# A ring of nine slots for the upper image halves, the third corner packed ahead of the halo's issue, and the halo split two statistics later

## The chip, the cores and the metric

The kernel runs on one core of a Trainium2 chip. The metric is device microseconds of one execution, from arrays in the chip's memory to the output in that memory. Of the kernel before, three timed runs are known (1153.64, 1157.33 and 1157.41 us, median 1157.33) and one profiled execution of 1150.73 us.

## The reference

```python
def _gn(v, G=16, eps=1e-5):   # 16 groups of 2 channels, mean and variance over the group's 2*256*256 values
    ...
# x: (16, 32, 256, 256), f32
# layer 0: spectral convolution
x_ft = jnp.fft.fft2(_gn(x)); x_sub = x_ft[:, :, :16, :16]
out_sub = jnp.einsum('bimn,iomn->bomn', x_sub, w_real + 1j * w_imag)
x = x + ifft2(out_sub placed in zeros).real
# layer 1: 3x3 convolution, done by 512x512 transforms
sp = ifft2(einsum('bihw,oihw->bohw', fft2(pad(_gn(x))), fft2(pad(weight)))).real
out = sp[:, :, 128:384, 128:384] + bias
x = x + out
```

The crop starts at 128 of a linear convolution of size 258, so only the corner of the image from row 126 and column 126 on meets the convolution; its result lands in the upper left 130 x 130 of the output, and elsewhere the layer adds the bias alone.

## The kernel before, in words

A sample is 32 channels of 256 x 256, 8 MB in f32. It is held in on-chip memory as two halves of 128 image rows (the partition is the row): t=0 is the upper half, t=1 the lower one, each 32 channels x 256 columns. Two such buffers, `img[0]` and `img[1]` (line 58), are used in turn for even and odd samples. A half moves in four quarters of 8 channels (1 MB each), in the order q = 3, 2, 1, 0 (`QS`).

Each engine has its order written out by hand; semaphores count events. In step n, the following goes on.

TensorE (lines 380 to 521) transforms the quarters of sample n over the rows (L393), turns the column sums (L406), and in between turns the corner of the *previous* sample, nine pieces in all (`corner_turn`, L373), each four blocks of four columns. A corner turn v reads a tile `pk` into which the corner piece was packed: pieces 0 and 1 by ScalarE (L551), pieces 2 to 8 by GpSimd (`pack`, L674). ScalarE normalises the turned piece and rounds it to f16 (L571, L574); GpSimd takes the f16 remainder (`low_half`, L705). From the third quarter on, TensorE puts pieces of the previous sample's 3 x 3 convolution in between (`conv_piece`, L359), 53 pieces in 9 units; units 0 to 4 have all 32 channels, units 5 to 8 have half of them. The first piece needs the *halo*: the last two image rows of the upper half, which go as two more columns beside the lower half in `gn`. GpSimd issues its DMA (L734) when the x1 adds of the sample are done; VectorE normalises and splits it (`halo_split`, L802 to L809), in the run of statistics of the next sample, before the first statistic of the third quarter.

VectorE computes 32 statistics of sample n (L841), then the moments (L846 to L850). TensorE sums these over the partitions (L417) and VectorE goes on to the variance, the scaled spectrum and `xdiag`; the mixing (L445), the turn back (L454) and the inverse transforms (L472, L495) follow on TensorE. The spectral result is added to the image in blocks of 2 channels x 256 columns, 20 by VectorE from the accumulation banks (L976) and 12 by ScalarE's copy and GpSimd's add (L644, L727): the *x1 adds*. VectorE also adds the convolution units to the upper half of the previous sample (`conv_add`, L795), unit 0 within the last statistics, unit 1 behind the variance, 2 to 4 behind `xdiag`, 5 to 8 between the x1 adds.

SyncE issues the large DMAs of `turn_over(n)` (lines 277 to 309): the lower quarters of sample n-1 are stored (L284) and the two edge rows copied (L288); then, when the corner is packed and each quarter is stored, the lower quarters of sample n+1 are fetched (L265) into the same place; then, when 7 convolution units are added, the upper quarters 3 and 2 are stored (L302) and, each after its store has landed, fetched anew; when all 9 are added, the same with 1 and 0; last the edge rows (L309). So every wait in this list also holds back what stands behind it.

## Time and profile before

| | us |
|---|---|
| median of three timed runs | 1157.33 |
| profiled execution | 1150.73 |
| its span | 1148.9 |
| TensorE matmuls busy | 999.5 (87%) |
| VectorE busy | 837.9 (73%) |
| GpSimd busy | 547.4 (48%) |
| ScalarE busy | 533.3 (46%) |
| moved by DMA | 274.95 MB, mean 239 GB/s |

The span is the time from the first to the last instruction of the program. Busy shares are means over stages of different kinds: a sample takes some 68 us, in which the statistics and corner turns fill about 24 us and the mixing, the inverse transforms and the x1 adds the rest. In a timeline row stand the start and the length in us, the engine, the source line, the operation, the tiles it writes and reads, their shape, the number of instructions merged, and in brackets the idle time ahead and what ended it.

### The profile page before, as it was taken

To read this page: it belongs to the slowest core of one execution; us is meant where nothing else is said; L and a number is where in the kernel's file an instruction comes from. 1 tells how busy PE (TensorE), PEld (TensorE's weight loads), DVE (VectorE), ACT (ScalarE), POOL (GpSimd) and SP (SyncE) were. 2 spreads that over 40 slices of the span, in tenths; PEclk is the share of its full clock that TensorE was granted. 3 is DMA by queue.
4 is the path that set the end of the run, shared out by engine and by line. 5 is a ranking of instruction groups with operands and counts; after the bars stand their busy time and mean duration, and the time that the engine had idled before them with its cause. 6 is when DMAs were issued, how large, how long until landed. Compare 5 with 4: busy or idle time off the path is not lost. (4 is left out here: it accounts for less than half of the span.)

```text
span 1148.9 us, 32893 instructions
## 1 busy us (share of the span) xinstructions
PE 999.5 (87%) x14038; PEld 712.8 (62%) x14038; DVE 837.9 (73%) x1939; ACT 533.3 (46%) x933; POOL 547.4 (48%) x530
## 2 busy tenths in 40 slices
PE   3578989899898988989899898989989798998976
PEld 0325748576584856748485674847657485765756
DVE  5669696877958778595877869587795968779541
ACT  2236363544636354372535536354463635446341
POOL 3646281734718164381725528173462716447271
PEclk9659999999999999999999999999999999999989
DMA  9926296795949779494985959689595967959075
GB/s 323 348 92 190 80 335 204 260 299 163 316 157 317 264 223 314 150 348 150 301 290 174 306 169 344 193 262 313 171 311 162 339 219 234 314 180 309 32 257 159
DMA packets 271792, 274.95 MB, mean 239 GB/s; under 512 B 6112, under 2 KB 271264, under 8 KB 271392
## 3 DMA queue, kind: packets, MB, share of 16 engines
q1 hardware_dynamic: 269632, 271.91, 72.4%
q8 instruction: 111, 1.82, 0.6%
q0 software_dynamic: 1056, 0.54, 0.2%
q10 hardware_dynamic: 960, 0.41, 0.1%
q14 instruction: 33, 0.27, 0.1%
HBM read 137.02 MB, written 134.75 MB: 237 GB/s over the span
## 5 line engine op out<-in xcount | busy, mean ns | idle before, releaser
L359 PEld LDWEIGHTS bank<-wconv,gn 128*128 128x128 f16 x7632 | 414.6, 99 | 40.6 <-issue 38.6
L359 PE MATMUL bank<-wconv,gn 128*128 128x96 f16 (+3 forms) x7632 | 435.9, 217 | 0.0
L727 POOL TENSOR_TENSOR img<-img,half 128x512 f32<-128x512 f32 x192 | 239.9, 1274 | 196.5 <-ACT half L644 194.6
L841 DVE BATCH_NORM_STATS2 stats<-img 128x6 f32<-128x512 f32 x512 | 308.5, 685 | 2.7 <-DMA img<-in_x_dram 2.7
L976 DVE TENSOR_TENSOR img<-bank,img 128x512 f32<-128x512 f32 x320 | 202.9, 685 | 75.5 <-PE bank L495 75.3
L795 DVE SCALAR_TENSOR_TENSOR img<-bank,nu,img 128x512 f32<-128x512 f32 (+1 forms) x144 | 98.9, 695 | 131.1 <-PE bank L359 130.6
L644 ACT ACTIVATE half<-bank 128x512 f32<-128x512 f32 x192 | 106.4, 598 | 189.6 <-PE bank L495 187.3
L705 POOL TENSOR_TENSOR gn<-half,gn 128x512 f16<-128x512 f32 x144 | 149.9, 1041 | 71.3 <-ACT gn L574 70.7
L495 PE MATMUL bank<-shared,et 32*128 32x512 f32 x1024 | 151.0, 672 | 33.7 <-DVE img L976 21.3
L393 PE MATMUL bank<-img,cf 128*32 128x512 f32 x1024 | 139.9, 669 | 15.9 <-DMA img<-in_x_dram 15.9
L711 POOL TENSOR_TENSOR erow<-erow,ecol 32x260 f32<-32x260 f32 x16 | 10.9, 681 | 293.7 <-ACT ecol L582 293.7
L373 PEld LDWEIGHTS bank<-ident,pk 128*128 128x128 f32 x528 | 58.5, 144 | 109.2 <-issue 61.1
L373 PE MATMUL bank<-ident,pk 128*128 128x128 f32 x528 | 88.4, 288 | 34.1 <-POOL pk L674 29.5
L571 ACT ACTIVATE half<-bank,sc 128x512 f32<-128x512 f32 x144 | 105.8, 734 | 26.4 <-PE bank L373 25.6
L674 POOL COPY pk<-img 128x512 f32<-128x512 f32 (+1 forms) x112 | 110.1, 983 | 3.9 <-PE bank L373 3.9
L495 PEld LDWEIGHTS bank<-shared,et 32*128 32x128 f32 x1024 | 44.3, 196 | 79.4 <-DVE img L976 60.0
L574 ACT ACTIVATE gn<-half 128x512 f16<-128x512 f32 x144 | 85.9, 597 | 4.6
L393 PEld LDWEIGHTS bank<-img,cf 128*32 128x32 f32 x1024 | 28.7, 117 | 73.0 <-issue 51.0
L599 ACT ACTIVATE colsum<-bank 128x512 f32<-128x512 f32 x64 | 38.1, 595 | 73.9 <-PE bank L393 73.8
L604 ACT ACTIVATE shared<-bank 128x512 f32<-128x512 f32 x64 | 67.7, 1057 | 3.4 <-PE bank L406 3.4
L472 PE MATMUL bank<-cst,colsum 32*32 32x256 f32 x1024 | 66.2, 397 | 0.2 <-DVE colsum L895 0.2
L617 ACT ACTIVATE opair<-bank 32x128 f32<-32x128 f32 x64 | 17.2, 269 | 102.2 <-PE bank L445 101.0
(115 smaller groups left out, 799.9 us busy)
## 6 DMA issues: line engine op xcount, KB each, us to landing
img<-in_x_dram SPq DMA_DIRECT2D x128, 1024.0 KB, 7.9
out_dram<-img SPq DMA_DIRECT2D x128, 1024.0 KB, 9.9
img<-in_mix_dram SPq DMA_DIRECT2D x2, 1024.0 KB, 6.5
halo<-img POOLq DMA_DIRECT2D x32, 16.5 KB, 4.2
erow<-img SPq DMA_DIRECT2D x32, 16.2 KB, 6.0
out_dram<-erow SPq DMA_DIRECT2D x16, 32.5 KB, 6.4
half<-in_tap_dram SPq DMA_DIRECT2D x1, 288.0 KB, 8.1
et<-in_et_dram ACTq DMA_DIRECT2D x1, 128.0 KB, 7.3
```

Source lines behind the costliest of these rows:

```text
L359: last = nc.tensor.matmul(to, gn[:, gh, j, 2 - a:2 - a + P], w, start=(j == j0 and k == 0), stop=(j == j1 and k == len(jobs) - 1), skip_gr ...
L373: last = nc.tensor.transpose(bank[6 + v % 2][:, P * j:P * j + P], pk[:, v % 2, P * j:P * j + P], ident[:, :])
L393: last = nc.tensor.matmul(bank[0][32 * j:32 * j + 32, :], cf[:, t, :], img[k][:, t, 8 * q + j:8 * q + j + 5:4, :], start=(t == 0), stop=(t ...
L495: nc.tensor.matmul(bank[SBANK[b][j]][:, :], et[32 * j:32 * j + 32, t, :], trow[a][32 * j:32 * j + 32, :], start=True, stop=True).then_inc( ...
L571: nc.scalar.activation(z, bank[6 + v % 2][:, 0:w], ACT.Identity, bias=col(sc, GB), scale=col(sc, GS))\
L644: nc.scalar.activation(half[:, copied % 3, :], bank[SBANK[b][j]][:, :], ACT.Copy)\
L674: nc.gpsimd.tensor_copy(pk[:, v % 2, 0:P * (j1 - j0)].rearrange("p (w c) -> p w c", c=C), src)\
L705: nc.gpsimd.tensor_tensor(lo, z.rearrange("p (j h) -> p j h", h=P), hi, ALU.subtract).then_inc(g_lo, 1)
L727: nc.gpsimd.tensor_tensor(part, part, half[:, copied % 3, :], ALU.add).then_inc(x1_pool, 1)
L795: nc.vector.scalar_tensor_tensor(x1, ps, col(nu, BETA), x1, ALU.mult, ALU.add).then_inc(conv_added, 1)
L841: last = nc.vector.bn_stats(stats[:, c, :], img[k][:, :, c, :])
L976: nc.vector.tensor_tensor(part, bank[SBANK[b][j]][:, :], part, ALU.add)\
```

## The change

The upper halves no longer have a fixed place. One tensor `img` has 17 slots of 8 channels: 0 to 3 and 13 to 16 hold the lower halves of even and odd samples, 4 to 12 are a ring for the quarters of the upper halves, in which each new quarter goes to the slot after the last. There is one more slot than two samples need, so the first upper quarter (q=3) of sample n+1 finds a free slot at the start of `turn_over(n)` and is fetched ahead of the lower quarters; each further one goes to the slot of the quarter that was stored one place before it. Stores and fetches of the upper quarters alternate.

Where a sample's four slots wrap around the ring (samples 0, 2, 4, 9, 11 and 13 of 16), the upper half has two runs of channels. For these, the halo is fetched by two DMAs a row instead of one, and a convolution add that spans the cut becomes two instructions.

GpSimd packs the third corner piece (v=2) at the end of step n, ahead of the halo's DMA issue, instead of at the start of step n+1, behind it. VectorE splits the halo two statistics later. GpSimd waits for its own edge add. To make room for the slot, the small row tiles `halo`, `erow`, `ecol`, `cst` and `sel` share two tensors on different partitions, and `junk` lies in `stats`. Other lines only take the new names of the places (`lower(n)`, `piece(n, t, q)`, which is `img[:, slot(n, t, q)]`, and `both(n, q)`, the two halves of a quarter).

```diff
-        img = [sb(f"img{k}", [P, 2, C, W], f32) for k in range(2)]
+        img = sb("img", [P, 17, 8, W], f32)
...
-        halo = sb("halo", [C, 2, 4 * NBLK], f32)
-        erow = sb("erow", [C, 2, OUTW], f32)
-        ecol = sb("ecol", [C, 2, 4 * NBLK], f32)
+        rows = [sb(f"rows{k}", [3 * C, 2, 4 * NBLK], f32) for k in range(2)]
+        cst = rows[0][0:C].rearrange("p r j -> p (r j)")[:, 0:W]
+        halo = rows[0][C:2 * C]
+        erow = rows[0][2 * C:3 * C, :, 0:OUTW]
+        sel = rows[1][0:C].rearrange("p r j -> p (r j)")[:, 0:P + 1]
+        ecol = rows[1][2 * C:3 * C]
...
+        def slot(n, t, q):
+
+            return 13 * (n % 2) + q if t == 1 else 4 + (q - 3 - 4 * n) % 9
+
+        def lower(n):
+
+            return img[:, slot(n, 1, 0):slot(n, 1, 0) + 4].rearrange("p q c w -> p (q c) w")
+
+        def upper_runs(n):
+
+            cuts = [0] + [q for q in range(1, 4) if slot(n, 0, q) != slot(n, 0, q - 1) + 1] + [4]
+            return [(8 * q0, 8 * q1, img[:, slot(n, 0, q0):slot(n, 0, q0) + q1 - q0].rearrange("p q c w -> p (q c) w"))
+                    for q0, q1 in zip(cuts, cuts[1:])]
...
+        HALO_IN = [32 * sum(len(upper_runs(i)) for i in range(n)) for n in range(samples + 1)]
...
             for q in QS:
-                fetch(1, 1, 1, q)
+                fetch(1, 1, q)
+            for q in QS[0:2]:
+                fetch(1, 0, q)
             sp.wait_ge(weights_done, 1)
-            for q in QS:
-                fetch(1, 1, 0, q)
-
-            def turn_over(n, k, load):
+            for q in QS[2:4]:
+                fetch(1, 0, q)
+
+            def turn_over(n, load):
...
                 for i in range(2):
-                    sp.dma_start(erow[:, i, :], img[1 - k][i:i + 1, 1, :, 0:OUTW]).then_inc(erow_in, 16)
-
+                    sp.dma_start(erow[:, i, :], lower(n - 1)[i:i + 1, :, 0:OUTW]).then_inc(erow_in, 16)
                 if load:
-                    sp.wait_ge(halo_in, 32 * n)
+                    if n > 1:
+                        sp.wait_ge(high_stored[0], 16 * (n - 1))
+                    fetch(n + 1, 0, 3)
+
+                if load:
+                    sp.wait_ge(halo_in, HALO_IN[n])
                     sp.wait_ge(packed_first, 2 * n)
                     sp.wait_ge(packed, 7 * n)
                     sp.wait_ge(erow_in, 32 * n)
                     for q in QS:
                         sp.wait_ge(low_stored[q], 16 * n)
-                        fetch(n + 1, 1 - k, 1, q)
-
-                for pair, units in ((QS[0:2], 7), (QS[2:4], 9)):
-                    sp.wait_ge(conv_added, 9 * (n - 1) + units)
-                    for q in pair:
-                        sp.dma_start(outr[n - 1, 0, q], img[1 - k][:, 0, 8 * q:8 * q + 8, :]).then_inc(high_stored[q], 16)
-                    for q in pair:
-                        if load:
-                            sp.wait_ge(high_stored[q], 16 * n)
-                            fetch(n + 1, 1 - k, 0, q)
+                        fetch(n + 1, 1, q)
+
+                for q in QS:
+                    if q in (3, 1):
+                        sp.wait_ge(conv_added, 9 * (n - 1) + (7 if q == 3 else 9))
+                    sp.dma_start(outr[n - 1, 0, q], piece(n - 1, 0, q)).then_inc(high_stored[q], 16)
+                    if load and q < 3:
+                        sp.wait_ge(high_stored[q + 1], 16 * n)
+                        fetch(n + 1, 0, q)
...
                 nc.gpsimd.tensor_tensor(erow[:, :, :], erow[:, :, :], ecol[:, :, 0:OUTW], ALU.add).then_inc(edge_added, 1)
+                pool.wait_ge(edge_added, n + 1)
...
                     for v in range(TURNS):
-                        pack(n - 1, 1 - k, v + 2)
+                        if v > 0:
+                            pack(n - 1, 1 - k, v + 2)
                         low_half(n - 1, v)
...
+                pack(n, k, 2)
                 pool.wait_ge(x1_dve, N_DVE * n + N_DVE)
                 pool.wait_ge(x1_pool, N_ACT * n + N_ACT)
                 if n > 0:
                     pool.wait_ge(halo_done, n)
                 for r in range(2):
-                    pool.dma_start(halo[:, r, :], img[k][P - 2 + r:P - 1 + r, 0, :, COL0:W]).then_inc(halo_in, 16)
+                    for c0, c1, upper in upper_runs(n):
+                        pool.dma_start(halo[c0:c1, r, :], upper[P - 2 + r:P - 1 + r, :, COL0:W]).then_inc(halo_in, 16)
...
-                x1 = img[k][:, 0, c0:c0 + chans, w0:w0 + nw]
                 ps = conv_ps(m)[:, 0:nw * chans].rearrange("p (w o) -> p o w", o=chans)
-                nc.vector.scalar_tensor_tensor(x1, ps, col(nu, BETA), x1, ALU.mult, ALU.add).then_inc(conv_added, 1)
+                for lo, hi, upper in upper_runs(n):
+                    lo, hi, at = max(lo, c0), min(hi, c0 + chans), lo
+                    if lo < hi:
+                        x1 = upper[:, lo - at:hi - at, w0:w0 + nw]
+                        last = nc.vector.scalar_tensor_tensor(x1, ps[:, lo - c0:hi - c0], col(nu, BETA), x1, ALU.mult, ALU.add)
+                last.then_inc(conv_added, 1)
...
-                        if has_prev and i == 2 and c == 8 * q:
+                        if has_prev and i == 2 and c == 8 * q + 2:
                             halo_split(n - 1)
```

## Rows read from the trace of the kernel before

**Rows 1.** The page: span, busy time and share, clock in 40 slices.
```profile
span 1148.9 us, 32893 instructions
...
PE 999.5 (87%) x14038; PEld 712.8 (62%) x14038; DVE 837.9 (73%) x1939; ACT 533.3 (46%) x933; POOL 547.4 (48%) x530
...
PEclk9659999999999999999999999999999999999989
```
**Rows 2.** Waits, who waited for whom: us in total, times, longest.
```profile
PE bank L373 <- POOL pk L674: 29.5, 26, 3.4
...
PE bank L393 <- DMA img<-in_x_dram: 15.9, 16, 2.7
...
DVE bank L802 <- DMA img<-in_x_dram: 8.8, 10, 1.4
...
PE bank L417 <- DVE moments L850: 6.3, 13, 2.3
```
**Rows 3.** Timeline of TensorE, 634 to 654 us.
```profile
634.19 0.63 PE L373 MATMUL bank<-ident,pk 128*128 128x128 f32 x4 [1.61 <-POOL pk L674]
...
636.60 0.65 PE L373 MATMUL bank<-ident,pk 128*128 128x128 f32 x4
...
638.44 0.63 PE L373 MATMUL bank<-ident,pk 128*128 128x128 f32 x4 [0.40 <-POOL pk L674]
640.64 1.92 PE L393 MATMUL bank<-img,cf 128*32 128x512 f32 x16 [1.58 <-DMA img<-in_x_dram]
...
644.22 3.16 PE L359 MATMUL bank<-wconv,gn 128*128 128x64 f16 x45
...
653.95 0.49 PE L417 MATMUL bank<-moments,ones 128*128 128x128 f32 x2 [0.24 <-DVE moments L850]
```
**Rows 4.** Timeline of VectorE, 630 to 654 us.
```profile
630.05 9.59 DVE L841 BATCH_NORM_STATS2 stats<-img 128x6 f32<-128x512 f32 x16
640.63 1.66 DVE L802 TENSOR_SCALAR bank<-halo,sc 32x66 f32<-32x66 f32 x4 [0.99 <-DMA img<-in_x_dram]
...
642.81 0.45 DVE L809 TENSOR_TENSOR gn<-bank,gn 128x66 f16<-128x66 f32 x1
...
653.66 0.23 DVE L850 SCALAR_TENSOR_TENSOR moments<-stats,meansq 128x64 f32<-128x64 f32 x1
```
**Rows 5.** Timeline of SyncE's queue, 619 to 638 us.
```profile
619.86 5.01 SPq L265 DMA_DIRECT2D img<-in_x_dram  x2
624.91 3.21 SPq L302 DMA_DIRECT2D out_dram<-img  x2
634.70 3.19 SPq L265 DMA_DIRECT2D img<-in_x_dram  x2
```
**Rows 6.** Timeline of GpSimd, 631 to 643 us.
```profile
631.98 1.01 POOL L734 DMA_DIRECT2D halo<-img  x2 [0.55 <-issue]
632.99 1.06 POOL L674 COPY pk<-img 128x512 f32<-128x512 f32 x1
...
641.40 1.13 POOL L674 COPY pk<-img 128x512 f32<-128x512 f32 x1
```
**Rows 7.** Line L734, the halo's DMAs: from issue to landing.
```profile
DMA to landing us min/median/max: 2.1/4.2/4.8
```
**Rows 8.** Timeline of VectorE in the tail: two convolution adds.
```profile
1118.26 0.75 DVE L795 SCALAR_TENSOR_TENSOR img<-bank,nu,img 128x512 f32<-128x512 f32 x1 [2.69 <-PE bank L359]
...
1133.60 0.52 DVE L795 SCALAR_TENSOR_TENSOR img<-bank,nu,img 128x288 f32<-128x288 f32 x1 [1.00 <-PE bank L359]
```
**Rows 9.** Timelines of VectorE and TensorE in the tail: halo and convolution.
```profile
1109.68 0.45 DVE L809 TENSOR_TENSOR gn<-bank,gn 128x66 f16<-128x66 f32 x1
...
1110.19 4.59 PE L359 MATMUL bank<-wconv,gn 128*128 128x64 f16 x45
```
**Rows 10.** Timeline of TensorE at 703 us, the next sample's second quarter.
```profile
703.40 3.50 PE L393 MATMUL bank<-img,cf 128*32 128x512 f32 x16
```
**Rows 11.** Line L393 in a window: length, PE busy, PEld busy, clock, DMA, GB/s.
```profile
705.00:707.00 2.00, 1.90 (x12) 0.17 (x4) 0.50 1.05 349
```

More of the change, by code:

```diff
@@ L77, in bass_spectral_then_conv @@
         half = sb("half", [P, 3, 512], f32)
-        halo = sb("halo", [C, 2, 4 * NBLK], f32)
-        erow = sb("erow", [C, 2, OUTW], f32)
-        ecol = sb("ecol", [C, 2, 4 * NBLK], f32)
+        rows = [sb(f"rows{k}", [3 * C, 2, 4 * NBLK], f32) for k in range(2)]
[4 more added lines that the diff above has]
+        ecol = rows[1][2 * C:3 * C]
         gn = sb("gn", [P, 2, NBLK, OUTW], f16)
         prod_sum = sb("prod_sum", [32, 2, C], f32)
-        junk = sb("junk", [P, 3 * C], f32)
+        junk = stats[:, :, :].rearrange("p c s -> p (c s)")[:, 0:3 * C]
         wconv = sb("wconv", [P, 2, K3, 2, TAPW, C // 2], f16)
@@ L94, in bass_spectral_then_conv @@
         mask_g = sb("mask_g", [P, C], f32)
-        sel = sb("sel", [32, 2 * P], f32)
         nu = sb("nu", [P, 12], f32)
@@ L98, in bass_spectral_then_conv, with both, piece @@
         bank = [ctx.enter_context(nc.psum_tensor(f"bank{k}", [P, 512], f32)) for k in range(8)]
-        wraw = img[1][:, 0].rearrange("p c w -> p (c w)")[:, 0:2 * 2048].rearrange("p (r f) -> p r f", r=2)
+        def slot(n, t, q):
[6 more added lines that the diff above has]
+                    for q0, q1 in zip(cuts, cuts[1:])]
+        def both(n, q):
+            a, b = sorted(slot(n, t, q) for t in range(2))
+            return img[:, a:b + 1:b - a]
+        def piece(n, t, q):
+            return img[:, slot(n, t, q)]
+        wraw = img[:, slot(1, 0, 0):slot(1, 0, 0) + 2].rearrange("p s c w -> p s (c w)")
         wide = half[:, :, :].rearrange("p a b -> p (a b)")[:, 0:K3 * TAPW * C]
@@ L311, in _ @@
             for n in range(1, samples + 1):
-                turn_over(n, n % 2, n < LAST)
+                turn_over(n, n < LAST)
             for q in range(4):
@@ L394, in step @@
                                 bank[0][32 * j:32 * j + 32, :], cf[:, t, :],
-                                img[k][:, t, 8 * q + j:8 * q + j + 5:4, :], start=(t == 0), stop=(t == 1))
+                                img[:, slot(n, t, q), j:j + 5:4, :], start=(t == 0), stop=(t == 1))
                     last.then_inc(cols_mm, 1)
@@ L549, in pack @@
                     act.wait_ge(prods_ready, n + 1)
-                src = img[k][:, 1, :, COL0 + 16 * v:COL0 + 16 * v + 16].rearrange("p c w -> p w c")
+                src = lower(n)[:, :, COL0 + 16 * v:COL0 + 16 * v + 16].rearrange("p c w -> p w c")
                 nc.scalar.activation(pk[:, v, :].rearrange("p (w c) -> p w c", c=C), src, ACT.Copy).then_inc(packed_first, 1)
@@ L672, in pack @@
                 j0, j1 = CORNER[v]
-                src = img[k][:, 1, :, COL0 + 4 * j0:COL0 + 4 * j1].rearrange("p c w -> p w c")
+                src = lower(n)[:, :, COL0 + 4 * j0:COL0 + 4 * j1].rearrange("p c w -> p w c")
                 nc.gpsimd.tensor_copy(pk[:, v % 2, 0:P * (j1 - j0)].rearrange("p (w c) -> p w c", c=C), src)\
@@ L725, in step @@
                         pool.wait_ge(s_copied, N_ACT * n + copied + 1)
-                        part = img[k][:, t, 8 * a + 2 * j:8 * a + 2 * j + 2, :].rearrange("p c w -> p (c w)")
+                        part = piece(n, t, a)[:, 2 * j:2 * j + 2, :].rearrange("p c w -> p (c w)")
                         nc.gpsimd.tensor_tensor(part, part, half[:, copied % 3, :], ALU.add).then_inc(x1_pool, 1)
                         copied += 1
+                pack(n, k, 2)
                 pool.wait_ge(x1_dve, N_DVE * n + N_DVE)
@@ L802, in halo_split @@
                     last = nc.vector.tensor_scalar(halo_ps[32 * d:32 * d + 32], halo[:, :, d:4 * NBLK:4],
-                                                   sc[0:C, GS:GS + 1], sc[0:C, GB:GB + 1], ALU.mult, ALU.add)
+                                                   sc[C:2 * C, GS:GS + 1], sc[C:2 * C, GB:GB + 1], ALU.mult, ALU.add)
                 last.then_inc(halo_step, 1)
@@ L840, in step @@
                             conv_add_of(0)
-                        last = nc.vector.bn_stats(stats[:, c, :], img[k][:, :, c, :])
+                        last = nc.vector.bn_stats(stats[:, c, :], both(n, q)[:, :, c - 8 * q, :])
                     if i == 3:
@@ L974, in add_x @@
                     dve.wait_ge(s_mm, 32 * n + 4 * b + j + 1)
-                    part = img[k][:, t, 8 * a + 2 * j:8 * a + 2 * j + 2, :].rearrange("p c w -> p (c w)")
+                    part = piece(n, t, a)[:, 2 * j:2 * j + 2, :].rearrange("p c w -> p (c w)")
                     nc.vector.tensor_tensor(part, bank[SBANK[b][j]][:, :], part, ALU.add)\
@@ L1043, in _tables @@
     mask2 = np.repeat(same[:, :, None] / 512.0, 2, 2).astype(np.float32)
-    sel = np.zeros((32, 2 * P), np.float32)
+    sel = np.zeros((32, P + 1), np.float32)
     sel[1, :P] = 1
```

18 lines of the change are left out of this document (9 added, 9 removed).

## The prediction

> **What bounds the kernel now.** I read the page first: the span is 1148.9 us and the execution took 1150.73 us, so 1.83 us lie outside the span; TensorE is busy 87% of it, VectorE 73%, GpSimd 48% [rows 1]. No engine is full, and the clock of TensorE was granted at 0.9 to 1.0 from the fourth slice on [rows 1]. So I went to the waits. Three of them are what this change aims at: TensorE waits 29.5 us in 26 pieces for corner packs of GpSimd, it waits 15.9 us in 16 pieces for images, and VectorE waits 8.8 us in 10 pieces ahead of the halo split (L802) for images [rows 2]. A wait counts only if it ends last, and for that one needs the timelines of one sample; I took the one in the middle of the run.
>
> On TensorE [rows 3] the stretch from the first corner turns to L417 (the sums of the moments) is full of small waits: 1.61 us for the third pack, 0.40 for the fifth, 1.58 for the image quarter q=1. And then, at 653.95, it waits 0.24 us for VectorE's moments. That last one is the important one: it stands 13 times in the waits, 6.3 us in all [rows 2]. On VectorE [rows 4] the same stretch holds 16 statistics in 9.59 us (0.60 each), 0.99 us of waiting for the image, the halo split from 640.63 to 643.26 (2.63 us), the other statistics, and the moments at 653.66: not idle anywhere else. So VectorE's chain ends this stage, and TensorE is only 0.24 us behind it. I call S the start of the statistics (630.05). Without its image wait VectorE has the moments at S + 22.62, and L417 can start 0.29 later, at S + 22.91. What goes from TensorE's waits ahead of L417 is worth nothing beyond that; what goes from VectorE's image wait counts in full.
>
> **The change, part by part.**
>
> *Ring, and the order of SyncE.* Two fetches were issued from 619.86 on, the second at the end of that row (about 624.5), the moment its own store had landed; then two stores, then a gap, and the fetches of q=1 and q=0 from 634.70 on [rows 5]. In the new order the fetch of q=1 waits only for the store of q=2, the same event that released the second fetch at 624.5; the two stores behind it started at 624.91 without a gap, so the ninth convolution unit was already added. So q=1 is asked for at about 624.5 instead of 634.7, 10 us earlier, and q=0 after q=1's store has landed, at some 631 to 634 instead of 637.5. The image wait was 1 to 1.6 us on this sample [rows 3, 4]; 10 us cover it several times. q=3 is fetched half a sample ahead and q=2 at 619.9. I take the whole of VectorE's image wait as gone: -8.8 us [rows 2]. Bounds: 0 (if the queue is so full that an earlier issue lands no earlier) and -8.8 for VectorE; TensorE's 15.9 us are no part of the sum, since L417 waits for VectorE. I take the full value, since the row of VectorE's wait is the nearest there is and 10 us are far more than any one of its pieces.
>
> *Third pack ahead of the halo's issue.* GpSimd ends its x1 adds at 631.43 (the halo row starts at 631.98 after 0.55 of issue), issues two DMAs in 1.01 us, packs from 632.99 to 634.05, and then alternates pack and low half, one pair in (641.40 - 632.99) / 4 = 2.1 us [rows 6]. TensorE's third corner turn waited 1.61 us for that pack. Now the pack runs at about 631.5 to 632.55, so the third turn starts 1.5 us earlier. But the amount of work ahead of the fourth pack is unchanged: adds, one pack, the issue, one low half. It still ends at 636.2, the fifth at 638.3. TensorE, early by 1.5 us, does 1.9 us of transforms and stands ready for the fourth turn at 635.1: it waits 1.0 us for the fourth pack and starts it at 636.2 instead of 636.60. The fifth turn comes at 638.4 as before. So this edit moves the wait from the third pack to the fourth and gives 0.4 us there and nothing at the fifth. Worth: 0 (bounds 0 and -0.24 a sample, the gap at L417).
>
> *Halo split two statistics on.* It issues the same instructions; it only finishes later: S + 18 x 0.60 + 2.63 = S + 13.42, or 643.47 here, against 643.26 with the wait of before. The convolution's first piece waits for it on TensorE, with the seventh corner turn, all weights and everything behind. It started at 644.22 [rows 3] because the image came late; with no image wait TensorE would be there at about 642.7 and now waits some 0.8 us. From that piece to L417 TensorE needs 653.95 - 644.22 - 0.24 = 9.49 us, so it is ready at S + 13.42 + 9.49 = S + 22.91: exactly where VectorE's moments let it go. Worth 0, with no slack left on either side. What the later place buys is cover for the halo's DMA: the second issue starts about 3.5 us after S, landing takes 4.2 us, at most 4.8 [rows 7], so it is there by S + 8.3, against S + 10.8 when it is asked for.
>
> *Two runs in six samples.* Slots go round nine, and the upper half of samples 0, 2, 4, 9, 11 and 13 wraps, so it has two runs (cuts after 3, 2 and 1 quarters). For these the halo is issued in four DMAs instead of two. At 0.5 us each [rows 6] GpSimd starts its first low half 1.0 us later, and all packs after it: the seventh (before 641.40 to 642.5 [rows 6]) ends at 643.6, its turn starts there, and the convolution at 644.1, which is 0.6 us after the halo split. L417 follows 0.6 us later. Bounds: 0 (if an issue of half the channels took half the time) and 6 x 1.0 = 6 us; I take 6 x 0.5 = +3.0, nearest to the row.
> The convolution add is split as well. A full one takes 0.75 us, one of 288 elements 0.52 [rows 8]: 1.03 ns an element and 0.22 us fixed. There are 5 or 7 more in such a sample, 7 + 5 + 7 twice over = 38, hence 8.5 us more of VectorE work. Of these, unit 0's lies in the tied stage (0.15 to 0.22 us, but TensorE is 0.6 late there anyway), those of units 1 to 6 lie ahead of waits for TensorE, and only unit 8's in samples 4 and 13 stands ahead of a drain that TensorE waits for. I take +0.3; bounds 0 and 8.5 (if no cover held).
> The Trainium skill, "VectorE: DVE Perf Modes", section "The TRN2 errata — SBUF-src ops pay a fixed extra latency per instruction", gives 120 cycles of fixed cost for a PSUM source, and at 0.96 GHz that would be 0.125 us an instruction, an estimate of 4.8 us for the 38. The two rows above say 0.22, and I go by them.
>
> *GpSimd's wait for its own edge add* (L711 in before) is an instruction of some tenths in a pause of many microseconds: 0. *The tables in rows, junk in stats, sel at half width* move memory and no instruction: 0. *First samples:* two fetches of sample 1 no longer wait for the weights; sample 1 is used 40 us later: 0.
>
> *The tail.* After the last sample nothing covers the halo. VectorE had the low part of the halo from 1109.68 on for 0.45 us, and the convolution started at 1110.19 [rows 9]: the halo ended last. The pack of 1.06 us ahead of the issue [rows 6] moves that by as much: +1.0 us (bounds 0.5, if part of it falls out of the half-clock stretch, and 1.6).
>
> **Sum.** -8.8 + 3.0 + 0.3 + 1.0 = -4.5 us on the profiled 1150.73, 1146.2. The three timed runs have the median 1157.33, 6.6 us above the profiled one; the same difference gives 1152.8, and I say 1153. A change under 0.5% (5.8 us) is about what cannot be told from none here; the forecast lies just inside it.
>
> **Rivals.**
> *A larger gain.* The profiled run was the fastest of the four. If what made the others 3 to 6.6 us longer is waiting for images, this change takes that too: -4.5 and another -3 to -6.6 from 1157.33, about 1148. For it: how long an image takes to land depends on what else is queued, so it varies from run to run. Against: the difference may be clock as well. Chance 0.27.
> *TensorE takes VectorE's place.* The image wait goes, but the split two statistics later (1.2 us) and the shifted packs make TensorE end the stage at S + 23.5 in every sample, not six. Then 15 x 0.6 = 9 us are paid where the sum has 3, and 1.0 + 0.3 in tail and adds: +1.5 us or so, about 1158. For it: both chains tie to a tenth. Against: in the other nine samples GpSimd has no more to do. Chance 0.20.
> *Slower: half clock on a stretch without slack.* From 705 to 707 us TensorE was granted 0.50, which is 1.2 of 2.4 GHz, right after the stretch of short corner turns and waits, and its sixteen matmuls of L393 took 3.50 us instead of 1.92 [rows 3, 10, 11]: 1.6 us. Before the change such a fall mostly hid behind the image wait. Now TensorE is on the chain from the halo split to L417. If in nine of fifteen samples a fall lands there, it costs 9 x 1.6 = 14.4 us against the 4.5 gained: +9.9, about 1167; at three falls (4.8 us) the gain is gone, and above seven the kernel is over 0.5% slower. For it: the new waits for the fourth pack and for the halo are idle time of TensorE just ahead. Against: the time waited in total shrinks. Chance 0.11.
> The Trainium skill, "TensorE: Matmul & The Clock Gate", section "What's actually happening", holds that the low clock is the default and activity alone lifts it; by that rule the time depends on where the idle pieces stand and not only on their sum. The row at 705 agrees with it as far as it goes.
> *The change does not do what it says*: the earlier fetches land no earlier, because they queue behind the same stores. Then only the costs stay: +4.3, about 1162. Against it stands the store-to-fetch gap on SyncE from 628 to 634.7, in which fewer transfers were queued. Chance 0.04.
>
> **How the numbers follow.** The forecast has 0.38, with its own range 1148 to 1157. Below 1151.5 (0.5% faster) lie the larger gain and a good third of the forecast: 0.42. Above 1163.1 lie most of the slower rival: 0.11. The rest, 0.47, is no change that can be told. The range that leaves out 2 in 10 runs from 1144 to 1162: below it the larger gain at its best, above it the half clock.
>
> **What the new profile would show.** Waits of VectorE's L802 line and of L393 for images gone but for the first sample (if not, the ring did nothing). TensorE's 29.5 us for packs smaller at the third turn and new at the fourth, the fifth turn where it was. In the samples after 0, 2, 4, 9, 11 and 13 four halo issues, 2 us, and the seventh turn about 0.6 us later than in the others. L359 waiting for L809's successor (the end of the halo split) by up to 1 us a sample. From the first statistic to L417 22.9 us in nine samples, 23.5 in six. In the tail the convolution starting 1 us later after the last x1 add. It would be wrong if that stretch stays at 23.6 on average, or if the stages after L417 change length, where I say nothing moves.

## The result, and the profile after

The changed kernel takes 1141.18 us (median of four runs, 1139.43 to 1141.36) against 1155.49 us (four runs) of the kernel before: a ratio of 0.9898, interval 0.9852 to 0.9943. In a later set of runs, side by side on one chip, it was 1141.16 us (six runs) against 1151.95 us (25 runs), ratio 0.9894, interval 0.9859 to 0.9929. So it is 1.0 to 1.1% faster, 11 to 14 us, where the forecast was 4.5 us, and the time lies below the forecast's range of 1144 to 1162. Ratios and intervals, here and below, leave out runs over 1.5% above the fastest of their kernel (none of the kernel before or of the changed one, one of ring_alone and of order_alone, two of order_pack_halo, seven of ten of halo_four), while medians and mean clocks are over all runs.

The page of the changed kernel answers to [rows 1]: the span, the busy shares, the granted clock in 40 slices.

```profile
span 1137.5 us, 32959 instructions
...
PE 988.2 (87%) x14038; PEld 709.4 (62%) x14038; DVE 845.9 (74%) x1977; ACT 527.8 (46%) x933; POOL 551.5 (48%) x542
...
PEclk9779999999999999999899999999999999999979
```

The span fell by 11.4 us, TensorE's busy time by 11.3 us with the same 14038 matmuls, and its share stayed at 87%. That is the first surprise: a change that was to take waits away took *work time* away. (That the two differences are almost equal is chance: the work time that went was partly hidden behind waits, as the stages below show.) Where it went stands in the groups by line. L393 before and L423 after are the same 1024 matmuls, the transforms of the quarters; the columns are busy us, mean ns, idle time ahead and what ended it.

```profile
L393 PE MATMUL bank<-img,cf 128*32 128x512 f32 x1024 | 139.9, 669 | 15.9 <-DMA img<-in_x_dram 15.9
```
```profile
L423 PE MATMUL bank<-img,cf 128*32 128x512 f32 x1024 | 128.5, 621 | 3.5 <-DMA img<-in_x_dram 3.5
```

The idle time for images fell by 12.4 us, as the ring was to do. But the matmuls themselves took 11.4 us less, and nothing of them was changed: 48 ns less each is time at half clock that is not there. Of the 11.4 us, 2.4 lie in the first sample (12.7 against 10.3), where there is no corner turn and no halo for the change to act on; the other 9.0 came again in a second profile of the changed kernel. The granted clock of the whole execution was 0.947 in the profiled run of before and 0.959 in this one; over all runs it was 0.940 (before, 25 runs) and 0.956 (after, six runs).

The waits of the changed kernel answer to [rows 2]. Its lines have other numbers: L403 is L373 of before (corner turns), L389 is L359 (convolution), L447 is L417 (sums of the moments), L841 to L848 are L802 to L809 (halo split), L880 is L841 (statistics).

```profile
PE bank L403 <- POOL pk L704: 31.4, 39, 2.0
...
PE bank L389 <- DVE gn L848: 12.7, 12, 1.7
...
PE bank L447 <- DVE moments L889: 6.7, 10, 4.9
...
DVE bank L841 <- DMA rows<-img: 4.1, 1, 4.1
...
PE bank L423 <- DMA img<-in_x_dram: 3.5, 3, 2.7
```

VectorE's wait of 8.8 us for images ahead of the halo split is gone; what is left of L841 is the one wait for the halo in the tail. TensorE's wait for packs is not smaller, 31.4 against 29.5 us, but it is in 39 pieces of at most 2.0 us and not in 26 of at most 3.4. The new wait for the halo split (L848) is 12.7 us in 12 pieces. S is again the first statistic of a sample, the samples are counted from 0, and an undisturbed sample is one without a stretch at half clock between S and the next S. One sample in the middle, TensorE from 692 to 713 us:

```profile
692.44 1.92 PE L423 MATMUL bank<-img,cf 128*32 128x512 f32 x16
695.26 0.63 PE L403 MATMUL bank<-ident,pk 128*128 128x128 f32 x4 [0.89 <-POOL pk L704]
695.72 0.60 PE L436 MATMUL bank<-ident,colsum 128*128 128x128 f32 x4
697.33 0.63 PE L403 MATMUL bank<-ident,pk 128*128 128x128 f32 x4 [1.01 <-POOL pk L704]
697.89 1.93 PE L423 MATMUL bank<-img,cf 128*32 128x512 f32 x16
...
702.95 3.17 PE L389 MATMUL bank<-wconv,gn 128*128 128x64 f16 x45 [0.79 <-DVE gn L848]
...
712.65 0.49 PE L447 MATMUL bank<-moments,ones 128*128 128x128 f32 x2 [0.21 <-DVE moments L889]
```

Against [rows 3]: the 1.61 us ahead of the third turn are gone, the fourth turn now waits 0.89 and the fifth 1.01, the convolution waits 0.79 for the halo split. VectorE in the same sample, against [rows 4]:

```profile
689.51 10.77 DVE L880 BATCH_NORM_STATS2 stats<-img 128x6 f32<-128x512 f32 x18
700.30 1.63 DVE L841 TENSOR_SCALAR bank<-rows,sc 32x66 f32<-32x66 f32 x4
...
702.44 0.45 DVE L848 TENSOR_TENSOR gn<-bank,gn 128x66 f16<-128x66 f32 x1
...
712.37 0.23 DVE L889 SCALAR_TENSOR_TENSOR moments<-stats,meansq 128x64 f32<-128x64 f32 x1
```

Eighteen statistics without a wait, the split done at S + 13.38 (forecast 13.42), L447 at 712.65 - 689.51 = S + 23.14 (forecast 22.91; before 23.90 in the sample shown). This is a sample after one with two runs. GpSimd ahead of it, against [rows 6]:

```profile
689.86 1.08 POOL L704 COPY pk<-img 128x512 f32<-128x512 f32 x1
690.89 2.04 POOL L768 DMA_DIRECT2D rows<-img  x4
692.95 1.15 POOL L735 TENSOR_TENSOR gn<-half,gn 128x512 f16<-128x512 f32 x1
...
757.13 1.08 POOL L704 COPY pk<-img 128x512 f32<-128x512 f32 x1
758.15 1.04 POOL L768 DMA_DIRECT2D rows<-img  x2
759.20 1.14 POOL L735 TENSOR_TENSOR gn<-half,gn 128x512 f16<-128x512 f32 x1
```

The pack and the issue now follow each other without the 0.55 us that stood ahead of the issue before. Two DMAs take 1.04 us, four 2.04. In the second of the two samples (one run) VectorE started at 755.82 and L447 at 778.97, S + 23.15: the same as with two runs.

That is the undisturbed stage. Over samples 1 to 15 the sums of the moments came at S + 23.64 on average before and at S + 23.42 after (23.44 in the second profile), where the forecast makes 23.15. In samples 7 to 9 TensorE waited 1.7 us for the halo split and ran the convolution behind it at half clock (granted 0.50 from 498.1 to 501), and L447 came at S + 24.2; in samples 1 and 12 the transforms of the third quarter took 2.9 and 3.1 us, and it came at S + 23.7. From there to the next sample's first statistic the mean went from 44.15 to 43.81 us (43.86), where the forecast says that nothing moves. So of the 11.4 us between the two profiles, 3.3 lie ahead of L447, 4.8 behind it and 3.9 ahead of sample 1, and the tail gives 0.6 back.

SyncE's queue, against [rows 5]: the fetch of q=1 at 683.31, 6.2 us ahead of the first statistic at 689.51, where before it was 4.65 us behind it [rows 4, 5].

```profile
678.17 0.38 SPq L290 DMA_DIRECT2D img<-in_x_dram  x1
681.22 0.37 SPq L333 DMA_DIRECT2D out_dram<-img  x1
683.31 0.38 SPq L290 DMA_DIRECT2D img<-in_x_dram  x1
683.73 2.56 SPq L333 DMA_DIRECT2D out_dram<-img  x1
688.77 0.38 SPq L290 DMA_DIRECT2D img<-in_x_dram  x1
```

So the questions were: what brings less half clock, the ring or GpSimd's order; and how much of the gain is image waits.

### The profile page after: what moved, and what is told of

The parts are those of the page before. It is cut to its first block and busy times, and to the rows that moved or that the text cites. A ratio compares the mean times of both kernels' runs of the same rounds, so it can differ in the third digit from the quotient of the medians.

```text
span 1137.5 us, 32959 instructions
## 1 busy us (share of the span) xinstructions
PE 988.2 (87%) x14038; PEld 709.4 (62%) x14038; DVE 845.9 (74%) x1977; ACT 527.8 (46%) x933; POOL 551.5 (48%) x542
## 5 line engine op out<-in xcount | busy, mean ns | idle before, releaser
L389 PEld LDWEIGHTS bank<-wconv,gn 128*128 128x128 f16 x7632 | 411.1, 99 | 56.4 <-issue 38.5
L389 PE MATMUL bank<-wconv,gn 128*128 128x96 f16 (+3 forms) x7632 | 433.6, 217 | 12.7 <-DVE gn L848 12.7
L880 DVE BATCH_NORM_STATS2 stats<-img 128x6 f32<-128x512 f32 x512 | 308.1, 677 | 2.4 <-DMA img<-in_x_dram 2.3
L833 DVE SCALAR_TENSOR_TENSOR img<-bank,nu,img 128x512 f32<-128x512 f32 (+5 forms) x182 | 103.3, 592 | 127.6 <-PE bank L389 127.1
L741 POOL TENSOR_TENSOR rows<-rows 32x260 f32<-32x260 f32 x16 | 11.7, 732 | 287.9 <-ACT rows L612 287.9
L423 PE MATMUL bank<-img,cf 128*32 128x512 f32 x1024 | 128.5, 621 | 3.5 <-DMA img<-in_x_dram 3.5
L403 PEld LDWEIGHTS bank<-ident,pk 128*128 128x128 f32 x528 | 59.5, 147 | 111.5 <-ACT half L601 45.6
L403 PE MATMUL bank<-ident,pk 128*128 128x128 f32 x528 | 91.0, 294 | 34.5 <-POOL pk L704 31.4
L502 PE MATMUL bank<-rows,colsum 32*32 32x256 f32 x1024 | 63.8, 386 | 0.2 <-DVE colsum L934 0.2
L423 PEld LDWEIGHTS bank<-img,cf 128*32 128x32 f32 x1024 | 27.6, 113 | 56.4 <-issue 49.0
```

Source lines behind the costliest of these rows:

```text
L389: last = nc.tensor.matmul(to, gn[:, gh, j, 2 - a:2 - a + P], w, start=(j == j0 and k == 0), stop=(j == j1 and k == len(jobs) - 1), skip_gr ...
L403: last = nc.tensor.transpose(bank[6 + v % 2][:, P * j:P * j + P], pk[:, v % 2, P * j:P * j + P], ident[:, :])
L423: last = nc.tensor.matmul(bank[0][32 * j:32 * j + 32, :], cf[:, t, :], img[:, slot(n, t, q), j:j + 5:4, :], start=(t == 0), stop=(t == 1))
L833: last = nc.vector.scalar_tensor_tensor(x1, ps[:, lo - c0:hi - c0], col(nu, BETA), x1, ALU.mult, ALU.add)
L880: last = nc.vector.bn_stats(stats[:, c, :], both(n, q)[:, :, c - 8 * q, :])
```

## The experiments

Single runs of one kernel spread by up to 25 us, and the spread goes with the granted clock; so medians and mean clocks stand beside each other, and the comparison of kernels is by the ratio to the kernel before on the same chip (its median was 1151 to 1152 us, its mean clock 0.940 to 0.941, in each of the four sets of runs).

**1. The parts alone.** ring_alone is the changed kernel with two edits taken back:

```diff
-                        if v > 0:
-                            pack(n - 1, 1 - k, v + 2)
+                        pack(n - 1, 1 - k, v + 2)
...
-                pack(n, k, 2)
...
-                        if has_prev and i == 2 and c == 8 * q + 2:
+                        if has_prev and i == 2 and c == 8 * q:
```

> The changed kernel with the third pack put back behind the halo's issue and the halo split back ahead of the first statistic of the third quarter; only the ring and SyncE's order are left. Theory (the image waits were the gain): about 1141 to 1144 us, VectorE's image wait of 8.8 us gone, and the stretch from the first statistic to L417 near 23.0 in all samples. Rival (the order on GpSimd carries a good part): 1147 us or more.

1147.93 us (ten runs), ratio 0.9964, interval 0.992 to 1.0007; mean clock 0.943. Its profile has no image wait of VectorE ahead of the split left. So the ring does all that it was to do to the waits, and gains about 4 us (by the interval, at most 9). Of the two theories the first fails by its number, and by the stage: L447 is at S + 22.9 to 23.1 in six samples and at S + 23.3 to 24.6 in nine. Its ten runs fall into two groups, five of 1139.0 to 1144.1 us, as long as those of the changed kernel (1138.0 to 1144.0), and five of 1151.7 to 1160.5. The profiled one (1144.12) is of the first group; of the longer ones no trace was kept. The transforms of the profiled run:

```profile
L423 PE MATMUL bank<-img,cf 128*32 128x512 f32 x1024 | 141.2, 675 | 3.3 <-DMA img<-in_x_dram 3.3
```

The idle time is that of the changed kernel (3.3 against 3.5 us), the busy time that of the kernel before (141.2 against 139.9).

pack_alone is the kernel before with the opposite edit of the pack, and pack_halo_alone has this and the split two statistics later:

```diff
+                        if v > 0:
+                            pack(n - 1, 1 - k, v + 2)
-                        pack(n - 1, 1 - k, v + 2)
...
+                pack(n, k, 2)
```

> The kernel before with the pack ahead of the halo's issue and the split two statistics on, two full buffers as before. Theory (image waits): no gain, within 3 us of the kernel before, since the images still come late. Rival (GpSimd's order): 4 to 6 us faster, since the low halves start 0.55 us earlier after the last add and TensorE loses the 1.6 us ahead of its third corner turn.

1147.84 us, ratio 0.9976 (0.9939 to 1.0013), clock 0.954: 3.3 us by the medians, between the two theories and not to be told from no change.

> The kernel before with the pack ahead of the halo's issue alone. Theory: within 3 us of the kernel before. Rival: the halo lands late for the unmoved split, 0 to 1 us a sample slower. By the landing times (2.1 to 4.8 us from issue, against a split 9.6 us after the first statistic) the halo is there in time, so I expect no wait for it outside the tail.

1147.03 us, ratio 0.9952 (0.9923 to 0.9981), clock 0.952. It is faster, by 0.2 to 0.8%, so the first theory missed. The mean clock is up (0.952 against 0.940) with the pack ahead alone, in a kernel that still waits for its images (in the profile VectorE's wait ahead of the split is 4.1 us, TensorE's 23.9). But in that profile the transforms still take 138.3 us, so this pair alone does not show where the clock was gained. No wait for the halo appeared outside the tail. So the halo did not need its later split as cover.

order_alone has SyncE's alternating order, but two full buffers:

```diff
-                for pair, units in ((QS[0:2], 7), (QS[2:4], 9)):
-                    ...
+                for q in QS:
+                    if q in (3, 1):
+                        sp.wait_ge(conv_added, 9 * (n - 1) + (7 if q == 3 else 9))
+                    sp.dma_start(outr[n - 1, 0, q], img[1 - k][:, 0, 8 * q:8 * q + 8, :]).then_inc(high_stored[q], 16)
+                    if load and q < 3:
+                        sp.wait_ge(high_stored[q + 1], 16 * n)
+                        fetch(n + 1, 1 - k, 0, q + 1)
+                if load:
+                    sp.wait_ge(high_stored[0], 16 * n)
+                    fetch(n + 1, 1 - k, 0, 0)
```

> The kernel before, two full buffers, with only SyncE's order of the upper stores and fetches alternating (store 3, store 2, fetch 3, store 1, fetch 2, store 0, fetch 1, fetch 0). Theory A (the order does it, the extra slot does not): most of the image wait gone, within 3 us of the ring alone. Theory B (the extra slot does it, since it takes one fetch out of the full stretch): half of the image wait or more is left, 1148 us or more.

1145.0 us, ratio 0.9951 (0.9917 to 0.9984), clock 0.946. VectorE's wait ahead of the split is 1.3 us instead of 8.8, TensorE's 7.2 us, half of before (the profiled run is the longest of the ten, 1153.79). For the waits that count the order does most of it without a further slot: theory A.

**2. Parts together.** 

> The changed kernel once more, in five rounds beside the kernel before on the same chip. Runs so far spread by 14 us for one kernel, and the spread goes with the granted clock. Theory (two gains, image waits by the ring and order, half-clock time by the pack ahead): median 1141 us, 10 us under the kernel before, mean granted clock 0.955 or more against 0.940. Rival (the first four runs were lucky): 1145 us or more.

1141.16 us, ratio 0.9894, clock 0.956. The first result was not luck. In the profiled run of this kernel the first statistic of sample 1 is at 86.8 us, like in the profiled one of before (87.1; in the first profile of the changed kernel 83.2), and it ends at 1142.2 us, 6.7 us earlier; in the first profile 4 us of the 11.4 were already gained ahead of sample 1, at half clock in the first sample, where the change has nothing to act on. So these 4 us of the first comparison of profiles are no part of the change.

> The whole change without the extra slot: two full buffers, SyncE's stores and fetches of the upper quarters alternating, third pack ahead of the halo's issue, halo split two statistics on. Theory A (the extra slot is worth little): within 3 us of the changed kernel. Theory B (one fetch fewer in the full stretch counts): image waits come back because TensorE and VectorE ask earlier, 4 us or more above it.

1147.35 us (twelve runs), ratio 0.9929 (0.9894 to 0.9964), clock 0.952. TensorE's image wait is back, 29.3 us in the profile. By the medians it is 6.2 us above the changed kernel, as theory B has it; but its interval overlaps that of the changed kernel (0.9859 to 0.9929) from 0.9894 on, so what the slot is worth, 0 to 6 us, is not settled. Nor does the pack ahead show a gain on top of the alternating order with two buffers (order_alone 0.9951, this 0.9929).

> The changed kernel with the halo split back ahead of the third quarter's first statistic. Theory (TensorE and VectorE tie only through the later split; with it earlier TensorE has 1.2 us in hand and half-clock stretches hide there): 0 to 3 us faster than the changed kernel. Rival (the later split is needed as cover for the halo's DMA): VectorE waits for the halo in the samples with four issues, and the kernel is slower.

1140.69 us, ratio 0.9887; in eleven more runs

> The changed kernel with the halo split left at its old place, in more rounds, as it had 1140.7 us in six runs. Theory (the later split costs what it ties up: L447 at 22.9 us after the first statistic instead of 23.15): 1 to 4 us faster than the changed kernel, about 1139. Rival (they are one): within 1 us of 1141.2.

1142.61 us, ratio 0.9913 (0.9888 to 0.9939), clock 0.951. The halo split's place makes no difference that can be told, neither in the first six runs nor in the eleven: the rival holds. L447 does start at S + 22.9 in its undisturbed samples and not at S + 23.15. But against ring_alone (0.9964) the pack ahead is now worth 0.5 to 0.8%, 6 to 9 us: the larger part of the change's gain, though the intervals of ring_alone and of the eleven runs still touch (0.992 and 0.9939).

**3. The price of two more halo DMAs.** halo_four cuts the halo's DMAs in every sample (`halo_runs` always gives two runs):

```diff
-                    for c0, c1, upper in upper_runs(n):
+                    for c0, c1, upper in halo_runs(n):
```

> The changed kernel with the halo always issued as four DMAs (cut at channel 16 where the half has one run), so in 16 samples and not in 6. My first sum put 0.5 us a sample on two more issues: then this is 10 x 0.5 = 5 us slower than the changed kernel. Rival (the profile of the changed kernel shows L447 no later in such samples, since the 0.55 us ahead of the issue is gone): 0 to 1 us slower, with packs 1 us later and the convolution starting at the same point.

1155.61 us (ten runs, 1134.57 to 1159.42), mean clock 0.938. Both numbers missed. Nine of ten runs are 8.8 us and more above the changed kernel's median, one is faster than all of its runs. The ratio, 0.9938 (0.9882 to 0.9995), rests on three of the ten and cannot be told from the changed kernel's, so the 14 us between the medians are a statement on how often the longer times come, and no more. TensorE in its profile, a run of 1157.02 us:

```profile
705.38 0.63 PE L411 MATMUL bank<-ident,pk 128*128 128x128 f32 x4 [1.65 <-POOL pk L712]
...
707.45 1.09 PE L411 MATMUL bank<-ident,pk 128*128 128x128 f32 x4 [1.00 <-POOL pk L712]
708.47 2.89 PE L431 MATMUL bank<-img,cf 128*32 128x512 f32 x16
```

The wait for the fourth pack is 1.5 to 1.7 us in every sample but one (0.85). In the profile of the changed kernel it is 0.66 to 0.70 in six of the nine samples behind one with one run and 0 in the other three (samples 7 to 9), and 1.5 to 1.7 in four of the six behind one with two runs (the others have 0.81 and the 0.89 shown above); in all five exceptions the first turns had run at half clock. Right behind the two waits the transforms take 2.89 us here instead of 1.92. The trace granted 0.50 at this place and once more 34 us later, and so in each from sample 3 on:

```profile
638.80:642.00 3.20, 2.90 (x16) 1.29 (x20) 3.17 (x7) 2.79 (x4) 3.20 (x4) 0.50 1.09 385
...
672.90:676.00 3.10, 3.10 (x34) 2.57 (x35) 0.54 (x1) 0.35 (x1) 0.00 (x0) 0.50 0.00 0
...
707.10:710.00 2.90, 2.55 (x12) 1.11 (x16) 2.87 (x7) 2.83 (x4) 2.90 (x4) 0.50 1.09 387
```

(Stretch, its length, busy time of PE, PEld, DVE, ACT and POOL, clock, DMA share, GB/s.) These samples are 68.2 to 68.3 us long, all alike; an undisturbed one of the changed kernel is 66.3 us.

**4. Work instead of idle time.** If an idle piece of TensorE is what brings the half clock, filling it with useless work must help, though nothing comes earlier by it. The result of these transposes is overwritten by the turn behind them:

```diff
                     pe.wait_ge(z_ready, TURNS * n + v - 1)
+                    for i in range({2: 8}.get(v, 0) if n < LAST else 0):
+                        nc.tensor.transpose(bank[6 + v % 2][:, P * (i % 4):P * (i % 4) + P], ident[:, :], ident[:, :])
                     pe.wait_ge(packed, 7 * n + v - 1)
```

> The kernel before, with eight extra transposes of the unit matrix (their result is overwritten) on TensorE ahead of the third corner turn's wait for its pack, so that some 1.2 of the 1.6 us of idle time there are filled with work and nothing comes earlier. Theory (an idle piece of TensorE ahead of the second quarter's transforms brings the half clock, and that is what the pack ahead takes away): mean granted clock up from 0.940 to 0.948 or more, 3 to 6 us faster. Rival (the clock does not care for this piece, the pack's gain is its time): clock 0.940 as before, 0 to 5 us slower.

1144.07 us (seven runs), ratio 0.9938 (0.9907 to 0.9969), clock 0.952. Eight useless transposes a sample make the kernel *before* 7 to 8 us faster. Its timeline, and its transforms:

```profile
628.99 1.04 PE L372 MATMUL bank<-ident 128*128 128x128 f32 x8
630.69 0.66 PE L375 MATMUL bank<-ident,pk 128*128 128x128 f32 x4 [0.67 <-POOL pk L676]
631.28 1.92 PE L395 MATMUL bank<-img,cf 128*32 128x512 f32 x16
```
```profile
L395 PE MATMUL bank<-img,cf 128*32 128x512 f32 x1024 | 129.3, 624 | 9.6 <-DMA img<-in_x_dram 9.5
```

The transforms went from 139.9 to 129.3 us, 2.3 of the 10.6 us in the first sample, where no transposes were added, and none of those behind the third turn ran at half clock. But in this trace VectorE's image wait ahead of the split is 0.6 us as well, where the profile of before has 8.8. So on this kernel the trace does not part the clock from the image wait; the pair with the ring, in part 5, has no such wait on either side.

> The changed kernel with four such transposes ahead of each of the fourth and fifth corner turns' waits for packs, in which it idles 0.9 and 1.0 us. Theory: fewer half-clock stretches, mean clock 0.96 or more against 0.956, 1 to 4 us faster than the changed kernel's 1141.2. Rival: no difference in the clock, 0 to 2 us slower.

1143.04 us, ratio 0.992 (0.9889 to 0.9951), clock 0.956: no gain, the rival holds. Filling the pieces that are left ahead of the fourth and fifth turn (0.7 us, or 1.5 to 1.7 in four samples, and 1.0) with four transposes each does not pay by an amount that can be told.

> The same with the four and four transposes ahead of the fourth and fifth turns' waits. If filling helps both ways it is the fastest, 1136 to 1139 us; if filling only delays TensorE it is at 1141 us or more.

1139.78 us, ratio 0.9887 (0.985 to 0.9925), clock 0.958. The lowest median of that set, and not to be told from the changed kernel.

**5. The two open points.** ring_alone with the eight transposes:

> The ring and SyncE's order alone (pack behind the halo's issue, halo split unmoved: 1147.9 us, mean clock 0.943), plus eight overwritten transposes of the unit matrix on TensorE ahead of the third corner turn's wait. Theory (what the pack ahead gives is nothing but the idle piece of TensorE that it takes away): about the changed kernel's 1141.2 us and clock 0.95 or more, since image waits are gone by the ring and the idle piece by the filling. Rival (the earlier third turn itself is needed): 1146 us or more.

1138.24 us (six runs, 1134.61 to 1143.86), ratio 0.9888 (0.9845 to 0.9932), clock 0.959. That is the changed kernel's gain without the pack ahead: 9.7 us below ring_alone, and all six runs lie in or below the range of ring_alone's shorter group. VectorE waits for no image ahead of the split in either profile, and L447 came at S + 23.05 on average against S + 23.40. Its transforms are the fastest of all (2.9 of the 13.8 us to ring_alone lie in the first sample):

```profile
L425 PE MATMUL bank<-img,cf 128*32 128x512 f32 x1024 | 127.4, 616 | 3.5 <-DMA img<-in_x_dram 3.5
```

halo_four with eight transposes ahead of the fourth turn and four ahead of the fifth:

> The changed kernel with four halo DMAs in every sample (1155.6 us, clock 0.938, with a wait of 1.65 us ahead of the fourth corner turn), plus eight overwritten transposes there and four ahead of the fifth. Theory (the two more DMAs cost nothing on the way to L447 and all their 14 us come as half clock through this wait): 1139 to 1145 us, clock 0.95 or more. Rival (the packs being late costs by itself): 1150 us or more.

1138.08 us (six runs, 1136.24 to 1142.2), ratio 0.9888 (0.9851 to 0.9925), clock 0.963. All six are below nine of the ten runs of halo_four, so the longer times went with the idle piece. In the profile the fourth turn still starts at about S + 6.5 and waits some 0.5 us behind the useless work: the packs are as late as they were, and it does not matter.

## Why the prediction was wrong

The step that failed is the one on the third pack: "So this edit moves the wait from the third pack to the fourth and gives 0.4 us there and nothing at the fifth. Worth: 0". The wait did move to the fourth turn. But with the ring in place this is worth 6 to 9 us (ring_alone against ring_pack), and ring_alone_fill gets as much by filling the idle piece alone, with the pack where it was. In most samples behind one with one run, the 1.61 us of idle time in one piece became a piece of 0.67 and one of 1.0; four of the six others keep a piece of 1.5 to 1.7 us, one turn later. In the profile of before the second quarter's transforms ran at half clock (3.3 to 3.6 us) in six of the 13 samples with the long third wait; in both profiles of the changed kernel they did in none, and the third quarter's did in two samples (2.9 to 3.1 us), each behind a fourth wait of 1.5 to 1.7. The sum had no term for the clock at all, though the rows had it: at 703.40 the transforms took 3.50 us right behind such a wait [rows 3, 10, 11]. I priced that only as a rival, and with the wrong sign on the whole: I looked at the new, short waits and not at the long one that went. What the rival feared did happen too, in samples 7 to 9, where half clock behind the wait for the halo split put L447 at S + 24.2; it was less than what was gained.

Point by point:

- *Image waits, -8.8.* The row of VectorE went to zero as said. Its worth in time was less: ring_alone gains 3 to 4 us, interval -1 to 9. Part of the rest is the half clock behind the third turn, which the image wait had covered: in samples with half clock there the convolution started at S + 14.0 to 14.6 before, and in ring_alone still at S + 14.0 in five, and at S + 15.0 to 15.2 in the three behind a half with two runs. How the rest splits is not shown.
- *Third pack ahead, 0.* Measured 6 to 9 us with the ring, about 3 to 6 without it (pack_halo_alone 0.9976, pack_alone 0.9952).
- *The amount of work ahead of the fourth pack.* I had it unchanged. The 0.55 us ahead of the halo's issue (15 times before, never after) vanished behind the pack, and all later packs came that much earlier: the fourth turn at S + 5.7 instead of the forecast S + 6.15, the fifth at S + 7.8 and not "as before" at S + 8.4.
- *Halo split two on, 0 with both chains tied.* Right to a quarter of a microsecond: the split ended at S + 13.38, L447 at S + 23.0 to 23.15, in undisturbed samples, and ring_pack against the changed kernel shows no difference.
- *Two runs, +3.0.* On the way to L447 it was 0 in undisturbed samples: 23.15 us with four DMAs as with two, since 0.55 of the 1.0 us was already gained and the rest lay in the wait for the halo split. Their price, where it shows, is the longer idle piece ahead of the fourth turn and the half clock behind it: halo_four has it in nearly every sample and a median 14 us longer, and halo_four_fill, with the same DMAs, loses nothing.
- *Convolution adds, 8.5 us more of VectorE.* The group of them went from 98.9 us (144) to 103.3 us (182), 4.4 us for 38, or 0.12 us each, since they follow each other and overlap. I had 0.22 from the rows [rows 8] and set aside the estimate of 0.125 that the Trainium skill ("VectorE: DVE Perf Modes", section "The TRN2 errata — SBUF-src ops pay a fixed extra latency per instruction") leads to. The group agrees with that estimate. No loss of time by it shows in the stages: an undisturbed sample takes as long to L447 with the split adds as without.
- *Tail, +1.0.* Measured 0: from the first turn of the tail to the end 47.6 us before and after. From the last add to the end of the halo split it was 5.84 us before and 6.2 after, again with the 0.55 us off.
- *Base.* I put the profiled 1150.73 beside a median of 1157.33. The kernel before had 1144 to 1161 us in the later sets, median 1151 to 1152. The better value of the gain is about 11 us, and not the 14.3 of the first four runs. The forecast of 4.5 is too small by either.

The larger-gain rival had the direction (1148) but not the cause: it looked for more image waits in the slower runs. Within the kernel before, runs with more half clock are the longer ones, some 0.15 to 0.23 us for each us at half clock, in four sets of 11 to 31 runs; from 138.6 us at half clock (mean of the 25 runs of before) to 100.3 (the six of the changed kernel) are 38 us, hence 6 to 9 us by that slope. It is a slope over runs, not an experiment; the filling kernels are the experiment.

The Trainium skill's "TensorE: Matmul & The Clock Gate", section "What's actually happening", which says that the half clock is where the engine rests and that it takes activity to leave it, fits the filling runs: with useless activity the mean clock of the kernel before went from 0.941 to 0.952, that of ring_alone from 0.943 to 0.959. The prediction had quoted the rule and given its rival 0.11 on the slow side only. A rule on the clock speaks for a change as well as against it.

What stays open: why the falls in the later half of a sample (at 672.9 in halo_four, at the same place in before) come in some samples and not in others. The filling did not take them away: between S + 24 and S + 45 the granted clock is below 0.96 in eight samples of before and in nine of before_fill. No experiment was made on them, though 4.8 of the 11.4 us between the first two profiles lie behind L447. Nor is it known what decides whether a long wait is followed by half clock (six of 13 samples in before).

## What to carry to other kernels

On TensorE an idle piece ahead of dense matmuls can have two prices, its own length and the half clock behind it; look up the busy time of an unchanged group of matmuls (here 139.9 against 128.5 us for the same 1024) before believing that only waits changed. When a wait is broken into two short ones with work in between, count that as a possible gain even where the chain's length is the same. A few useless transposes in the wait are a cheap test of this, and with the ring they were as good as the real repair. And do not read such work time as time won: here 9 us of it went, while the stage that it stands in became 3.3 us shorter.

## What was not expected of the hardware

The half clock can come at the same two places of a sample for a whole run: in halo_four's profile each sample from number 3 on is 68.2 to 68.3 us with two falls. Seven of its ten runs lie at 1154.9 to 1159.4 us like the profiled one, and one is 1134.57 us, 21 us less than the median, with clock 0.962. So it seems that a repeating kernel has more than one steady pattern, and that a small shift (two DMA issues of 0.5 us) changes which it mostly falls into; only one of these runs was profiled, so this is argued and not shown. Medians of three or four runs of such a kernel are good to some 5 us and no better: the first four of before gave 1155.5, the later sets 1151 to 1152.
